# A new order within the GAT step, on TensorE, VectorE and ScalarE

### What is the reference?

```python
z = (x @ W).reshape(n, HEADS, ODIM)            # 4 heads of 64
el = jnp.sum(z * al, axis=-1); er = jnp.sum(z * ar, axis=-1)
e = leaky_relu(el[src] + er[dst], 0.2)
e_max = segment_max(e, dst)
ex = jnp.exp(e - e_max[dst])
denom = segment_sum(ex, dst)
out = segment_sum(z[src] * (ex / denom[dst])[:, :, None], dst)
out = elu(out + x + b)
```

### Which lines change?

In TensorE's step the spread of `er` and the transpose of the scores, both for step v+2, come ahead of the second half's sums, and the first half's sums come ahead of the transpose of the maximum; the transpose of the one-hots comes ahead of the node tables. On VectorE the scores come first in the step, and one-hots, picks, `place_er` and the scaling of the even rows come ahead of the node block's operations; the maximum stays behind them. ScalarE's copy of the transposed one-hots moves from the start of a step to the end of the one before.

```diff
@@ ScalarE
             exponentials(0, 0, 0)
             scale_odd_rows(0, 0)
+            copy_hotT(2)
...
             def step(quad, r, ahead):
-                if ahead >= 2:
-                    copy_hotT(v + 2)
                 if ahead >= 1:
                     exponentials(v + 1, (r + 1) % 4, 1 - u)
...
                     stage_places(nc, act, m, v + 4, group, staged[r], columns[r], staged_ready)
+                if ahead >= 3:
+                    copy_hotT(v + 3)
@@ TensorE
             def step(quad, r, ahead):
+                if ahead >= 2:
+                    spread_er(v + 2)
+                tile_sums(v, r, 0).then_inc(half_summed, 1)
                 if ahead >= 1:
                     transpose_max(v + 1)
-                tile_sums(v, r, 0).then_inc(half_summed, 1)
+                if ahead >= 2:
+                    transpose_scores(v + 2, u)
                 tile_sums(v, r, 1).then_inc(part_summed, 1)
-                if ahead >= 2:
-                    spread_er(v + 2)
                 if ahead >= 3:
                     block_er(v + 3, (r + 3) % 4, quad * 16 + (16 if r == 0 else 32))
                 factors(v, u)
                 if r == 0:
                     spread(quad)
-                if ahead >= 2:
-                    transpose_scores(v + 2, u)
                 window_sums(v, u)
+                if ahead >= 3:
+                    transpose_hot(v + 3, (r + 3) % 4)
                 if r >= 2 and layer == 0:
                     table(quad, r - 2)
                 if r == 2 and layer == 1:
                     to_rows(quad)
-                if ahead >= 3:
-                    transpose_hot(v + 3, (r + 3) % 4)
@@ VectorE
                 base = slot.base
+                if ahead >= 2:
+                    scores(v + 2, (r + 2) % 4, quad * 128 + (128 if r < 2 else 256))
                 if ahead >= 1:
                     differences(v + 1, 1 - u)
                 scale_first(v - 1, 1 - u, base)
                 add_window(v - 1, 1 - u, base)
                 if r < 3:
                     slot.base = load_base(dve, m, v)
+                if ahead >= 3:
+                    one_hots(v + 3, (r + 3) % 4)
+                node_picks(v, r)
+                if ahead >= 3:
+                    place_er(v + 3)
+                if ahead >= 1:
+                    scale_even_rows(v + 1, (r + 1) % 4)
                 if r == 0:
                     denominators(slot.n, quad, quad * 4 + 2)
                 if r == 2:
                     elu(quad)
                 if r == 3 and layer == 1:
                     output(quad, quad * 16 + 16)
-                if ahead >= 3:
-                    one_hots(v + 3, (r + 3) % 4)
-                node_picks(v, r)
-                if ahead >= 2:
-                    scores(v + 2, (r + 2) % 4, quad * 128 + (128 if r < 2 else 256))
-                if ahead >= 3:
-                    place_er(v + 3)
-                if ahead >= 1:
-                    scale_even_rows(v + 1, (r + 1) % 4)
                 if ahead >= 2:
                     maximum(v + 2, u, quad * 64 + ((r + 2) // 2 + 1) * 32)
```

### What did one profiled run look like?

The page is one execution under the profiler, slowest core; times in us unless marked ns, Lnnn a source line. Parts: engine busy times, 40 slices in busy tenths (PEclk is TensorE's granted clock), DMA queues, the critical chain, the costliest instruction groups (busy, mean ns, idle before and its releaser), DMA issues. The chain is left out here.

```text
span 3457.3 us, 75446 instructions
## 1 busy us (share of the span) xinstructions
PE 2566.9 (74%) x18540; PEld 1656.7 (48%) x18541; DVE 2600.6 (75%) x7838; ACT 1711.9 (50%) x6334; POOL 2542.5 (74%) x2628
## 2 busy tenths in 40 slices
PE   7788888888888857777677777775777777777666
PEld 5455555555555534444444444443444444444443
DVE  7677777877777757777777777775777777777777
ACT  5333333333333236556655666654656556666554
POOL 7677777777777657777777777765777777777774
PEclk9899989899889855655655555565555555555555
DMA  7444444444444434444444444433444444444443
GB/s 240 155 126 128 131 128 128 129 128 130 127 128 129 120 103 124 125 125 129 126 125 124 124 125 125 127 104 104 133 126 126 126 126 126 126 126 129 132 126 95
DMA packets 241741, 442.12 MB, mean 128 GB/s; under 512 B 84497, under 2 KB 134933, under 8 KB 241567
## 3 DMA queue, kind: packets, MB, share of 16 engines
q0 software_dynamic: 119808, 334.13, 35.3%
q1 hardware_dynamic: 121887, 107.49, 10.3%
HBM read 381.52 MB, written 59.88 MB: 128 GB/s over the span
## 5 line engine op out<-in xcount | busy, mean ns | idle before, releaser
L1666 POOL DMA_INDIRECT nodes<-z_rows,scratch x1664 | 1633.4, 982 | 587.6 <-issue 472.1
L1095 POOL DMA_INDIRECT scratch<-h_rows,scratch x832 | 836.4, 1005 | 263.8 <-issue 246.5
L1615 ACT ACTIVATE nodes<-nodes 128x64 f32<-128x64 f32 x3328 | 815.8, 334 | 0.1
L1245 DVE TENSOR_TENSOR nodes<-ce_w,scratch 128x768 f32<-128x768 f32 x416 | 377.1, 948 | 0.0
L1139 PE MATMUL ce_part<-nodes,scratch 128*32 128x128 f32 (+1 forms) x6656 | 314.6, 338 | 78.8 <-DVE nodes L1245 78.7
L1724 PE MATMUL ge_part<-nodes,scratch 128*32 128x260 f32 x3328 | 371.6, 590 | 0.3
L1119 PE MATMUL ce_w<-fc_sb,scratch 64*128 64x256 f32 x1664 | 272.9, 453 | 95.8 <-ACT scratch L1014 95.8
L1688 PE MATMUL ge_hotT<-scratch 128*128 128x4 f32 x416 | 115.7, 349 | 253.2 <-DVE scratch L848 253.0
L1139 PEld LDWEIGHTS ce_part<-nodes,scratch 128*32 128x32 f32 x6656 | 202.2, 122 | 185.6 <-DVE nodes L1245 96.2
L1053 ACT COPY nodes<-ce_part 128x512 f32<-128x512 f32 x104 | 60.9, 585 | 435.8 <-PE ce_part L1139 435.8
L1119 PEld LDWEIGHTS ce_w<-fc_sb,scratch 64*128 64x128 f32 x1664 | 167.5, 216 | 225.1 <-issue 198.8
(11 more groups left out here) (267 smaller groups left out, 5102.6 us busy)
## 6 DMA issues: line engine op xcount, KB each, us to landing
nodes<-z_rows,scratch POOLq DMA_INDIRECT x1664
nodes<-hT SPq DMA_DIRECT2D x56, 256.0 KB
scratch<-h_rows,scratch POOLq DMA_INDIRECT x832
z_rows<-scratch SPq DMA_DIRECT2D x28, 264.0 KB
z_rows<-nodes SPq DMA_DIRECT2D x28, 264.0 KB
hT<-scratch SPq DMA_DIRECT2D x28, 256.0 KB
hT<-nodes SPq DMA_DIRECT2D x28, 256.0 KB, 3.0
nodes<-x_rows SPq DMA_DIRECT2D x28, 256.0 KB
```

The costliest lines, as they stand in the source:

```text
L1095: nc.gpsimd.indirect_dma_start(xg[u][:, i * D:(i + 1) * D], None, m.h_rows, bass.IndirectOffsetOnAxis(ap=idx[r][:, k:k + 1], axis=0)).then ...
L1245: ins = V.tensor_tensor(out[:, :, 1 + 3 * k:4 + 3 * k, :], w[:, :, 2 + k:3 + k, :].broadcast_to([P, UNIT, 3, MUL]), x[:, :, 1:4, :], ALU.mult)
L1615: ins = nc.scalar.activation(head_rows(r, k, h), head_rows(r, k, h), ACT.Copy, scale=zg[r][:, at:at + 1])
L1666: nc.gpsimd.indirect_dma_start(zg[r][:, k * ZW:(k + 1) * ZW], None, m.z_rows[layer], bass.IndirectOffsetOnAxis(ap=idx[r][:, k:k + 1], axis ...
```

### How long did it take before?

| | |
|---|---|
| median of 3 runs | 3457.66 us (3456.81 to 3457.93) |
| profiled execution's own time | 3459.36 us |
| span of the profile | 3457.3 us |
| TensorE matmul busy | 2566.9 us (74%) |
| VectorE busy | 2600.6 us (75%) |
| ScalarE busy | 1711.9 us (50%) |
| GpSimd busy | 2542.5 us (74%) |
| granted clock of TensorE, 1330 to 2330 us | 0.60 |
| granted clock of TensorE, 2330 to 3457 us | 0.51 |

### What was expected?

GpSimd's gather issues in the two GAT stages were taken to set the pace. 3457.7 us, plus 0 us in the steady steps and 2 us for filling and draining, gave near 3459 us, range 3449 to 3484 us.

### Did it help?

Slower: a run takes 6.6% more time than it did.

The changed kernel takes 3683.98 us (median of 8 runs, 3682.85 to 3687.66), against 3457.23 us for the kernel before (8 runs, 3455.62 to 3462.1). The ratio is 1.0657, 95% interval 1.0646 to 1.0669: 6.6% or 226.8 us slower. The profiled execution took 3683.62 us, its span is 3681.7 us. No instruction was added: both spans hold 75446.

A forecast was written before the change was run, and what follows sets the result against it.

The forecast's parts named there:

- The gathers set the pace: In the two GAT stages GpSimd's gather issues bound the kernel: 1664 of 982 ns, eight making a step of about 10.3 us.
- The waits that the change takes away are worth nothing: Removed waits of VectorE and TensorE, such as 1.64 us for transposed scores, are off the path; GpSimd would issue at the same times.
- Slack falls from 7 us to 2 us but holds: Gather indices ready near 2012.6 instead of 2007.40 us, still before the issue at 2014.64 us read as first needing them.
- 0 us in the steady steps: In the GAT layers' steady steps, between filling and draining, the change would cost or gain 0 us.
- 6.5 us forecast: From a gather's landing over scores, transpose, second half's sums, their copy and scaling to the ready indices: 6.5 us with handovers.
- The rival of the prediction: Denominators and node work delay each quad's next step; indices miss GpSimd by 0.5 us in 52 quads: about 3485 us; slower, 0.28.
- 1 us more per layer for filling and draining: At each layer's filling and draining, work now stands behind the last landings: about 1 us more per layer.

### Why was the prediction wrong?

The main cause, as the runs show it: putting the scores at the head of VectorE's step made two rings of waits close through them, one over ScalarE's copy of the transposed one-hots and TensorE's spread of `er`, the other over ScalarE's index copy and GpSimd's gathers. Moving both copies ahead in ScalarE's step, with the new order of VectorE and TensorE kept, brought the kernel from 3684.0 to 3473.9 us, 210 of the 226.8 us. Moving the index copy alone gave 3698.7 us, in one run, and the other alone 3716.2 us. A ring is a chain of waits round the engines that comes back to the same instruction a step or two later; if its time per step is longer than GpSimd needs for eight gathers, it sets the pace in GpSimd's place.

**"The gathers set the pace" was right for the kernel before, and for what was lost.** The gathers' idle time rose from 587.6 to 800.3 us, which with 8.4 us more of busy time makes 221 of the 224 us by which the span grew. The instruction counts are equal, 75446 in both spans, and 213 of the 221 us are waiting. The Trainium skill's page "Trainium Architecture — The Big Picture", section Inside one NeuronCore, says that each engine has a stream of its own and that they meet only through semaphores. This case agrees: only the order within the streams was changed, and that alone cost 226.8 us.

**The waits that the change takes away are worth nothing: this step was right as far as it was tested.** With the denominators and the node work alone moved late in the kernel before, TensorE's waits for one-hots and scores fell from 92.4 and 46.1 us in 700 to 57.5 and 4.0 us, it waited 66.9 us for the reciprocal instead, up to 4.5 us at a time, and the kernel took 3454.4 us (ratio 0.9984 to 1.0004): no difference.

**"Slack falls from 7 us to 2 us but holds" is the step that failed, and with it "0 us in the steady steps".** It followed one path, from the landing of a gather over scores, sums and scaling to ScalarE's copy of the gather indices, and asked if that copy comes before GpSimd wants it. The stretch was sized about right: from the scores at 2020.41 us to the end of the index copy at 2027.34 us the changed kernel took 6.93 us, against 6.5 us forecast. But the scores did not start at the landing, and the steady steps did not cost 0 us. They cost 4.88 us a quad in layer 0 and 3.86 us in layer 1; over 26 quads in each layer that is about 227 us, the whole loss. Three things were wrong.

First, the scores have a second input, which the prediction did not follow. They need the spread of `er`, which needs ScalarE's copy of the one-hots, and that copy is the last thing in ScalarE's step. In the kernel before VectorE reached the scores late enough that this hardly mattered: in 800 us of layer 0 it waited 55.3 us there for gathers, and no wait for the spread is listed. In the changed kernel it waited 113.6 us for the spread and 11.9 us for gathers in the same 800 us. Over the whole kernel TensorE waits 292.3 us for that copy, against 2.8 us before, and VectorE 241.8 us for the spread, against 1.1 us.

Second, a path that starts and ends on the same engine's next step is not slack to be spent but a period. In a plain step of layer 1, from one copy of the one-hots to the next, it takes 8.90 us, under the 10.3 us of eight gathers. In a quad of layer 0 no step was under it: the first, where TensorE waited for the late reciprocal, took 13.65 us, the second, with ELU's exponentials on ScalarE, 10.96 us, and the last two, with the next layer's table, 11.55 and 11.15 us. A quad takes 46.35 us in layer 0 and 44.69 us in layer 1 on average, against 41.47 and 40.83 us before.

Third, a short step can't make up for a long one, since the other ring runs at about the pace of the gathers. With the copy of the one-hots moved ahead alone, it took 19.62 us from an index copy, over its gathers and the scores that wait for them, to the index copy two steps on (2014.00 to 2033.62 us), and GpSimd needs 20.6 us to issue two groups. Once the indices are late GpSimd starts late, the scores two steps on wait for those gathers, and the next index copy is late again. In that kernel VectorE's waits changed from the spread to the gathers (133.8 us in 700), and it took 3716.2 us. The changed kernel itself shows both rings in layer 1: in 800 us VectorE waited 68.0 us at the scores for gathers and 56.0 us for the spread.

Besides, the slack left out that a gather starts 0.9 us after the index copy ends, so of the 2 us forecast only about 1.1 us could be spent.

**The rival of the prediction was near, but sized far too small.** It let the indices miss GpSimd by 0.5 us in each quad, near 3485 us. In one quad of layer 0 GpSimd waited 1.30, 0.89 and 3.62 us for the index copy, where 0.30 us is the usual gap. The sum would have needed some 4 us: 226.8 us over 52 quads are 4.4 us each. And the index copy was not the lever: brought forward alone within ScalarE's step it gained nothing. VectorE then waited only for the spread (116.8 us in 700 of layer 0), and GpSimd still for the index copy (102.1 us). The Trainium skill's page "Perfetto Trace Analysis", section Optimization Strategy, advises to find the gaps on the engine that limits and to determine which semaphore blocks it. Here that finds ScalarE's index copy (L825), which is right as the place, but with that copy moved ahead the kernel took 3698.7 us in one run, no less than the changed kernel's 3684.0 us. The releaser of a gap is only the last link of a chain.

**Where the rest lies.** The parts don't add up. Scores and spread first, alone in the kernel before, cost 107.6 us; node work late alone cost nothing; the denominators put back in the changed kernel saved 72 us. In these runs the late reciprocal costs time only where the scores close a ring. That the ring carries TensorE's later delivery of the one-hots on is the likely reason; it was not tested apart. With the differences put ahead of the scores and the sums ahead of the spread the kernel took 3619.4 us, and with the scores then moved behind the one-hots too, 3469.4 us. So the differences are not the only thing that must not stand behind the scores: at 3619.4 us TensorE waited 87.4 us in 700 for VectorE's one-hots, and after the move no such wait is listed. It then waited 116.3 us for the scores instead, at next to no cost, so it is the times that show this and not the size of a wait.

**TensorE's clock is not the cause.** From 1800 to 2000 us its granted clock was 0.58 before and 0.53 in the changed kernel, both nearer to the lower level of 1.2 GHz than to 2.4 GHz. With both copies ahead it was 0.58 again. From 2700 to 2900 us the kernel before and the changed kernel both had 0.50, and the first issued 158 gathers where the second issued 143; the kernel with both copies ahead had 0.51 and issued 157.

What stays open: the kernels with the scores moved back and with both copies ahead took 11 and 13 us (0.3 to 0.4%) more than the kernel before beside them, and these were not traced to a place. No run moved the scores ahead without the spread of `er`, so their shares of the 107.6 us are not known. The forecast of 1 us more per layer for filling and draining was not measured by itself.

### What carries over to other kernels?

In a software pipeline over several in-order engines, before an operation is moved to the head of an engine's step, list all its inputs and follow each back round the engines until it meets that operation again. The time of that round, divided by the steps it spans, has to stay under the pace of the limiting engine in the longest step of the loop body, not only in a plain one. When the profile names a late releaser and moving it gains nothing, look at which other round still holds that releaser up: rings that both reach the pace have to be shortened together.

### What did the runs show of the hardware?

An indirect DMA that had to wait for its indices started 0.90 to 0.92 us after ScalarE's index copy ended (2013.75 to 2014.65 and 2027.34 to 2028.25 us in the changed kernel, 2014.20 to 2015.10 us with the one-hots' copy ahead). The same holds for all 83 such waits of over 0.6 us in the changed kernel between 1400 and 2200 and between 2600 and 3300 us. Issues back to back stand 0.30 us apart in both kernels. So indices that are copied less than 0.9 us before GpSimd could issue already cost time.

The last of the eight gathers that started at 2015.10 us, in the kernel with the one-hots' copy ahead, ended in the profile at 2024.95 us, and the scores that waited for them started at 2026.79 us, 1.84 us later. That the last of them ends in the profile before its data has landed fits the Trainium skill's "Perfetto Trace Analysis", section DMA Instruction — SWDGE (GPSIMD), by which the reported end is that of making the descriptors.
